# A GRU scan: the candidate summed from two halves of its bank, and input products spread evenly over the steps

**Profiler page.** How to read it: one execution, slowest core, us unless ns; L and a number is a source line. 1 busy time by engine, 2 the same in 40 slices (tenths; PEclk the granted TensorE clock), 3 DMA queues, 4 the chain that set the end, 5 groups by cost and what they waited for, 6 DMA issues and landing times.

```text
span 1041.4 us, 49306 instructions
## 1 busy us (share of the span) xinstructions
PE 1036.1 (99%) x21386; PEld 956.5 (92%) x21386; DVE 860.2 (83%) x2859; ACT 761.1 (73%) x1789; POOL 0.2 (0%) x4
## 2 busy tenths in 40 slices
PE   9999999999999999999999999999999999999998
PEld 4577999999999999999999999999999999999998
DVE  6978888888888898888988888888888887776665
ACT  6877777776777777767777777777777677665666
POOL 0000000000000000000000000000000000000000
PEclk9999999999999999999999999999999999999999
DMA  9312211101111001111011110011110100000001
GB/s 327 114 63 64 83 54 44 42 4 43 43 43 43 23 24 42 44 43 43 7 39 43 43 43 24 23 43 43 43 44 12 34 23 23 23 24 24 24 4 44
DMA packets 38488, 47.33 MB, mean 45 GB/s; under 512 B 2176, under 2 KB 34048, under 8 KB 37888
## 3 DMA queue, kind: packets, MB, share of 16 engines
q1 hardware_dynamic: 38000, 44.12, 12.6%
q10 hardware_dynamic: 272, 0.07, 0.0%
HBM read 27.40 MB, written 16.78 MB: 42 GB/s over the span
## 4 chain that ended last, share of the span: by engine, by line
PE 98%; DVE 1%; ACT 0%; issue 0%; DVEq 0%
PE acc L1323 41%; PE x_acc L1237 34%; PE acc L1331 14%; PE x_acc L1127 8%; PE x_acc L1258 1%; ACT gate L570 0%; PE acc L1251 0%; DVE gate L1020 0%; DVE q_full L1027 0%; DVE q_split L1009 0%; PE x_acc L1245 0%; DVE q_split L1025 0%; DVE sum_a L933 0%; DVE x_lo L873 0%; DVE gate L1038 0%
## 5 line engine op out<-in xcount | busy, mean ns | idle before, releaser
L1237 PE MATMUL x_acc<-x_hi,win_hi 128*128 128x256 f16 x1092 | 297.7, 273 | 0.0
L1237 PE MATMUL x_acc<-x_lo,win_hi 128*128 128x256 f16 x1092 | 297.6, 273 | 0.0
L1237 PE MATMUL x_acc<-x_hi,win_lo 128*128 128x256 f16 x1092 | 297.6, 273 | 0.0
L576 ACT ACTIVATE gate<-acc,unscale 128x128 f32<-128x128 f32 (+1 forms) x467 | 148.8, 368 | 103.8 <-PE acc L1323 102.2
L1323 PE MATMUL acc<-q_split,wrec_hi 128*128 128x64 f16 x5088 | 204.8, 193 | 0.1
L570 ACT ACTIVATE gate<-gate,unscale 128x128 f32<-128x128 f32 (+1 forms) x233 | 98.6, 444 | 136.3 <-DVE gate L1038 80.8
L1323 PE MATMUL acc<-h_split,wrec_lo 128*128 128x64 f16 x4096 | 180.2, 193 | 0.4 <-DVE h_split L1082 0.4
L1323 PEld LDWEIGHTS acc<-q_split,wrec_hi 128*128 128x128 f16 x5088 | 172.7, 98 | 0.4 <-DVE q_split L1009 0.4
L1331 PE MATMUL acc<-h_split,wrec_hi 128*128 128x128 f16 x2608 | 172.4, 219 | 0.2 <-DVE h_split L1009 0.2
L536 ACT ACTIVATE x_part<-x_acc,bias,part_unscale 128x256 f32<-128x256 f32 x312 | 155.1, 565 | 17.8 <-PE x_acc L1237 17.7
L1323 PEld LDWEIGHTS acc<-h_split,wrec_lo 128*128 128x128 f16 x4096 | 155.1, 98 | 5.4 <-issue 0.6
(11 more groups left out here) (144 smaller groups left out, 1435.7 us busy)
## 6 DMA issues: line engine op xcount, KB each, us to landing
out_dram<-x_blk SPq DMA_DIRECT2D x30, 512.0 KB, 3.2
x_blk<-x_dram SPq DMA_DIRECT2D x24, 512.0 KB, 4.0
x_blk<-x_dram SPq DMA_DIRECT2D x3, 1024.0 KB, 8.0
x_part<-wz_dram SPq DMA_DIRECT2D x4, 256.0 KB, 5.9
x_part<-wh_dram SPq DMA_DIRECT2D x4, 256.0 KB, 5.9
x_part<-wr_dram SPq DMA_DIRECT2D x1, 1024.0 KB, 10.2
x_part<-wz_dram SPq DMA_DIRECT2D x1, 1024.0 KB, 12.4
x_part<-wh_dram SPq DMA_DIRECT2D x1, 1024.0 KB, 15.4
```

Source lines behind the costliest of these rows:

```text
L576: nc.scalar.activation(gate[g][:, half, :], acc[g][:, half, :], func, scale=unscale[:, g:g + 1]).then_inc(gate_ready[g], 1)
L1237: mm = nc.tensor.matmul(in_halves(x_acc[bank][:])[:, j], weights[g][:, slot_w, k, j * P:(j + 1) * P], in_halves(values[m % 2][:, slot_x, : ...
```

**Old kernel.**

| | before |
|---|---|
| time, median of 3 runs | 1042.85 us (1042.57 to 1042.98) |
| span of the profiled execution | 1041.4 us |
| TensorE matmul (PE) busy | 1036.1 us, 99% |
| VectorE (DVE) busy | 860.2 us, 83% |
| ScalarE (ACT) busy | 761.1 us, 73% |
| PE in the chain that ended last | 98% |
| granted TensorE clock, mean | 1.000 |

**Task.**

```python
def step(h, inp):
    x_t, prop = inp
    comb = jnp.concatenate([x_t, h], axis=-1)
    z = jax.nn.sigmoid(comb @ Wz + bz)
    r = jax.nn.sigmoid(comb @ Wr + br)
    comb2 = jnp.concatenate([x_t, r * h], axis=-1)
    h_cand = jnp.tanh(comb2 @ Wh + bh)
    h_new = (1.0 - z) * h + z * h_cand
    h_next = jnp.where(prop, jnp.tanh(h_new @ Wp + bp), h_new)
    return (h_next, h_new)
...
x = x + scan(step)      # 128 steps, batch 64, width 512; prop every 4th step
```

**Change tried.** In six of eight steps of each block within `JOINT` (all without a propagation), C's hi by hi and hi by lo products become one matmul of 128 columns, VectorE adds the two halves of C's bank, ScalarE's tanh reads the sum, and C's bank is seeded with half of the input part in both halves. The 252 input products of a block are no longer given out as whole stages but by number, 30 a step and 36 in the two steps with a propagation, so that a stage can be divided between two steps. Up to 4 of them stand between C's lo-weight products and its joint ones.

```diff
+JOINT_CANDIDATE_AT = (0, 1, 2, 4, 5, 6)
+WITHIN_C = 4
-STAGES_AT = [((), (0, 1)), ((), (2, 3, 4)), ((), (5, 6)), ((7, 8), (9,)), ((), (10, 11, 12)), ((), (13, 14)), ((), (15, 16, 17)), ((18, 19), (20,))]
+SPREAD = (30, 30, 30, (24, 36), 30, 30, 30, (24, 36))
...
+        def ended(begin, stop):
+            return range(begin // PER_GROUP, stop // PER_GROUP)
...
+        def ahead_of_c(t):
+
+            begin = seven_fill_of(t)[0]
+            ahead = begin + (AHEAD_OF_C if joint_reset(t) else 0)
+            return ahead, min(ahead + WITHIN_C, begin - begin % PER_GROUP + PER_GROUP) if joint_candidate(t) else ahead
...
-                if t < T - 1:
+                if joint_candidate(t):
+                    squash_sums(C, ACT.Tanh, candidate_summed, 2 * candidates_before(t), HALVES)
+                elif t < T - 1:
                     squash(C, ACT.Tanh, t, HALVES)
...
-                    for n in stages_last:
+                    for n in ended(seven_first, seven_last):
                         read_stage(m + 1, n)
...
+                if joint_candidate(t):
+                    dve.wait_ge(product_done[C], t + 1)
+                    for half in HALVES:
+                        nc.vector.tensor_reduce(flat(gate[C][:, half]), acc_bank[C][:, :, half].rearrange("p n k b -> p (k b) n"), AX_X,
+                                                ALU.add).then_inc(candidate_summed, 1)
 
                 dve.wait_ge(gate_ready[Z], t + 1)
...
-                for n in stages_of(t)[0] + stages_of(t)[1]:
+                for n in ended(seven_fill_of(t)[0], seven_fill_of(t)[2]):
                     if ORDER[n][1] in (5, 6):
                         end_quarter(m + 1, n)
...
+            def sevenths(m, begin, stop):
+
+                for n in range(begin // PER_GROUP, (stop + PER_GROUP - 1) // PER_GROUP):
+                    stage(m, n, max(begin - PER_GROUP * n, 0), min(stop - PER_GROUP * n, PER_GROUP))
...
                 rec(C, wrec_lo, q_split, LOW, 0, into=into)
-                rec(C, wrec_hi, q_split, LOW, 0, into=into)
+                if not joint_candidate(t):
+                    rec(C, wrec_hi, q_split, LOW, 0, into=into)
                 pe.wait_ge(q_hi_ready, 2 * t + 2)
                 rec(C, wrec_lo, q_split, HIGH, 0, into=into)
-                rec(C, wrec_hi, q_split, HIGH, 0, into=into)
+                if not joint_candidate(t):
+                    rec(C, wrec_hi, q_split, HIGH, 0, into=into)
+                else:
+                    sevenths(m + 1, ahead, within)
...
-                if t < T - 1:
+                if joint_candidate(t):
+                    rec_both(C, q_split, LOW)
+                    pe.wait_ge(q_lo_ready, 2 * t + 2)
+                    rec_both(C, q_split, HIGH).then_inc(product_done[C], 1)
+                elif t < T - 1:
...
-                for n in stages_last:
-                    stage(m + 1, n, AHEAD_OF_C if joint_reset(t) and n == (stages_first + stages_last)[0] else 0)
+                    sevenths(m + 1, within, seven_last)
```

More of the change, by code:

```diff
@@ L38 @@
 JOINT = range(16, 109)
-AHEAD_OF_C = 4
+JOINT_CANDIDATE_AT = (0, 1, 2, 4, 5, 6)
+WITHIN_C = 4
 SQUARES_AT = (0, 1, 2, 3)
@@ L134, in fill_of, with seven_fill_of @@
         return first, (first + issued(t) + 1) // 2, issued(t)
-    def stages_of(t):
+    def seven_fill_of(t):
         m, s = divmod(t, BLOCK)
-        return STAGES_AT[s] if m + 1 in SEVEN else ((), ())
+        if m + 1 not in SEVEN:
+            return 0, 0, 0
+        first, share = sum(max(of) if isinstance(of, tuple) else of for of in SPREAD[:s]), SPREAD[s]
+        return (first, first + share[0], first + share[1]) if isinstance(share, tuple) else (first, first, first + share)
+    def ended(begin, stop):
+        return range(begin // PER_GROUP, stop // PER_GROUP)
     def sevens(m, g):
@@ L290, in gru_kernel @@
         seed_scale = sb("seed_scale", [P, 4])
-        half_seed_scale = sb("half_seed_scale", [P, 2])
+        half_seed_scale = sb("half_seed_scale", [P, GATES])
         x_pow2 = sb("x_pow2", [P, 2])
@@ L358, in gru_kernel @@
         half_seed_scale_ready, reset_summed, update_summed = sem("half_seed_scale_ready"), sem("reset_summed"), sem("update_summed")
+        candidate_summed = sem("candidate_summed")
         keep_ready, new_ready = sem("keep_ready"), sem("new_ready")
@@ L362, in gru_kernel @@
         p_hi_ready, p_lo_ready = sem("p_hi_ready"), sem("p_lo_ready")
-        out_ready, kept_x_ready = sem("out_ready"), sem("kept_x_ready")
+        out_ready = sem("out_ready")
         def propagates(t):
@@ L374, in joint_reset, with joint_candidate, candidates_before @@
             return joint(t) and t % BLOCK in JOINT_RESET_AT
+        def joint_candidate(t):
+            return joint(t) and t % BLOCK in JOINT_CANDIDATE_AT
         def resets_before(t):
             return sum(joint_reset(step) for step in range(t))
+        def candidates_before(t):
+            return sum(joint_candidate(step) for step in range(t))
+        def ahead_of_c(t):
+            begin = seven_fill_of(t)[0]
+            ahead = begin + (AHEAD_OF_C if joint_reset(t) else 0)
+            return ahead, min(ahead + WITHIN_C, begin - begin % PER_GROUP + PER_GROUP) if joint_candidate(t) else ahead
         def props_before(t):
@@ L564, in split_rec, with squash_sums @@
                     nc.scalar.activation(wrec_hi[g][:, rows], stage_rec[g][:, rows], ACT.Copy, scale=scale[:, g:g + 1]).then_inc(wrec_hi_ready[g], 1)
-            def squash_sums(g, summed, count, halves):
+            def squash_sums(g, func, summed, count, halves):
                 for n, half in enumerate(halves):
                     act.wait_ge(summed, count + n + 1)
-                    nc.scalar.activation(gate[g][:, half], gate[g][:, half], ACT.Sigmoid, scale=unscale[:, g:g + 1]).then_inc(gate_ready[g], 1)
+                    nc.scalar.activation(gate[g][:, half], gate[g][:, half], func, scale=unscale[:, g:g + 1]).then_inc(gate_ready[g], 1)
             def squash(g, func, count, halves):
@@ L595, in seed @@
                 added = x_part[t // BLOCK % 2][:, g, :, t % BLOCK, :]
-                if g == Z and joint(t) or g == R and joint_reset(t):
+                if g == Z and joint(t) or g == R and joint_reset(t) or g == C and joint_candidate(t):
                     act.wait_ge(half_seed_scale_ready, 1)
@@ L689, in _ @@
                 first, middle, last = (n // PER_GROUP for n in fill_of(t))
-                stages_first, stages_last = stages_of(t)
+                seven_first, seven_middle, seven_last = seven_fill_of(t)
                 wsum_gate, wsum_place = wsum_of(t)
@@ L695, in _ @@
                 if joint_reset(t):
-                    squash_sums(R, reset_summed, 2 * resets_before(t), HALVES)
+                    squash_sums(R, ACT.Sigmoid, reset_summed, 2 * resets_before(t), HALVES)
                 else:
@@ L713, in _ @@
                 if joint(t):
-                    squash_sums(Z, update_summed, JOINT.index(t), WHOLE)
+                    squash_sums(Z, ACT.Sigmoid, update_summed, JOINT.index(t), WHOLE)
                 else:
@@ L744, in _ @@
                         seed_behind(n, late, t + 1)
-                    for n in stages_first:
+                    for n in ended(seven_first, seven_middle):
                         read_stage(m + 1, n)
@@ L751, in _ @@
                         seed_behind(n, late, t + 1)
-                    for n in stages_last:
+                    for n in ended(seven_middle, seven_last):
                         read_stage(m + 1, n)
@@ L1049, in _ @@
                 if t == JOINT[0] - 2:
-                    nc.vector.tensor_scalar(half_seed_scale[:], seed_scale[:, R:Z + 1], 0.5, None, ALU.mult).then_inc(half_seed_scale_ready, 1)
+                    nc.vector.tensor_scalar(half_seed_scale[:], seed_scale[:, R:C + 1], 0.5, None, ALU.mult).then_inc(half_seed_scale_ready, 1)
+                if joint_candidate(t):
[3 more added lines that the diff above has]
+                                                ALU.add).then_inc(candidate_summed, 1)
                 dve.wait_ge(gate_ready[Z], t + 1)
@@ L1060, in _ @@
                     nc.vector.scalar_tensor_tensor(out=last_x, in0=keep[:], scalar=h_unscale, in1=last_x, op0=ALU.mult,
-                                                   op1=ALU.subtract).then_inc(kept_x_ready, 1)
+                                                   op1=ALU.subtract).then_inc(keep_ready, 1)
                     for n, half in enumerate(HALVES):
@@ L1064, in _ @@
                         nc.vector.tensor_tensor(new[:, half, :], gate[C][:, half, :], gate[Z][:, half, :], ALU.mult).then_inc(new_ready, 1)
-                    dve.wait_ge(kept_x_ready, 1)
+                    dve.wait_ge(keep_ready, T + 1)
                     for n, half in enumerate(HALVES):
@@ L1225, in wait_stage, with stage @@
                     pe.wait_ge(c22_out, count)
-            def stage(m, n, begin=0, stop=PER_GROUP):
```

(27 more changed lines are left out.)

**Estimate beforehand.** The prediction took TensorE's issue time, without a gap where the change acts, to set the pace. It summed 1042.85 - 2.5 (matmuls) + 56 + 3 (waits) + 10 (reduces) to about 1109 us, 1088 to 1126 in 8 of 10 cases.

**After the run.** New time over old: 1.0676, so slower.

The changed kernel took 1113.55 us (median of four runs, 1112.36 to 1114.53) against 1042.91 us: 1.0676 times as long, 95% interval 1.0662 to 1.0689, or 70.6 us more. The profiled execution has a span of 1112.2 us, 70.8 us above that of before.

What follows compares the result with a forecast made beforehand.

Steps and rivals of the forecast that it cites:

- The gain is only 0.03 us a step: C's matmuls on TensorE: replacing 32 of 64 columns by 16 of 128 saves some 2.5 us over 70 steps.
- Two stages begin in the step whose reading they need: Step 0's third stage waits for ScalarE's copy; in step 2 half of (R, 7) waits for VectorE's end of (R, 6).
- They cost 1.6 and 3.1 us a block, 56 us, and 3 us in the block before: TensorE idles 1.6 us in step 0, 3.1 in step 2: 56 us over 12 blocks, some 3 us before them.
- The reduces cost 10 us besides, in steps 4 to 6: VectorE, little idle there, gets 0.76 us more in each of steps 4 to 6: 0.8 us a block, 10 us.
- Nothing else: The sum held only the matmul saving, the two waits and the reduces: 1042.85 - 2.5 + 56 + 3 + 10 us.
- The other side, about 1040 us, if neither reading is late: Products in hand cover both readings, only the matmul saving is left; chance of faster by over 0.2% 0.03, within 0.2% 0.02.

Runs made afterwards that it cites:

- the even spread alone: Changed kernel with no step having a joint candidate, so no new reduces, input products still spread evenly: 1075.93 us, 1.0314 of the kernel before.
- the joint candidate alone: Changed kernel with input products given out as whole stages again, as in the kernel before, joint matmuls and reduces kept: 1060.38 us, 1.0167 of the kernel before.

**Why the prediction was right, and where its terms missed.**

The main cause of the 70.6 us: by giving out input products by number, the change lets two stages of each block begin in the very step in which another engine, late in its own step, reads the bank that they need; TensorE, which works in program order, stands still until then. Over the kernel that is 50.6 us of gaps: 32.8 for VectorE's reading of the bank of (R, 6), the sixth of the seven products of the reset gate's inputs, and 17.8 for ScalarE's copy of the bank of the first. Exchanging two stages so that the first pair is no longer in one step took the kernel from 1113.6 to 1074.5 us, and moving the copy ahead of two seeds from there to 1061.5 us, with everything else of the change kept.

- *The gain is only 0.03 us a step, since 16 matmuls of 128 columns cost nearly as much as 32 of 64.* It held: in the changed kernel C's sixteen matmuls of 64 columns and sixteen of 128 start over 0.47 and 0.89 us, 1.36 us, against 48 of 64 columns at 29 ns, 1.40 us. The Trainium skill, "TensorE: Matmul & The Clock Gate", section "Back-to-back issue gap", gives about 81 ns a matmul of 128 columns for a sustained stream with weight loads, and N/2.4 + 2.5 ns for an isolated one, which by estimate makes 55.8 ns. These traces show 56 ns in a stream with new weights for every matmul; the measurement decides.
- *Two stages begin in the step whose reading they need.* Both waits are there, at the named places, one for each block.
- *They cost 1.6 and 3.1 us a block, 56 us, and 3 us in the block before.* The terms were somewhat too large: 1.41 and 2.54 us in a middle block, 48.6 us over the twelve blocks and 2.0 us in the one before them. What failed is that I added the whole time of the reduces to the lateness behind C and left C in its place. Four input products (0.44 us) now stand inside C, so C takes longer. In step 0 it is 1.83 us from C's first matmul to the first product behind it, before 1.43; of the 0.67 us of the two reduces only 0.24 reached the copy, which ended 3.10 us behind C, before 2.86, and not 3.3. In step 2 something else came to it. There C had taken 1.64 us before, with a pause of 0.24 us in it, against 1.81 now, and ended at 319.24; VectorE had this idle time and this start of `keep`, the old `h` weighted by Z, which now stands behind the reduces:
```profile
318.41 0.49 DVE L1009 TENSOR_TENSOR q_split<-q_full,q_split 128x128 f16<-128x128 f32 x2 [0.26 <-DVE q_full L1027]
...
320.09 0.42 DVE L1053 SCALAR_TENSOR_TENSOR keep<-gate,h_odd 128x256 f32<-128x256 f32 x1
```
With C longer and the idle time gone, the reduces start 0.36 us behind C's end, where `keep` had started 0.85 us behind it; what made that idle time is not shown. The end of (R, 6) came 4.23 us behind C, before 4.07, and not 4.8.
- *The reduces cost 10 us besides, in steps 4 to 6.* The size was too small and the place partly wrong: TensorE waits for q, the reset gate's product with `h` that C takes, in step 5 (0.42 us in most blocks) and in step 2 (0.36 us), 9.7 us in all. To that come shorter waits in steps 1, 4 and 6, where C's joint matmuls start 0.13 us late (0.24 us behind the product before them instead of 0.11), 4.6 us over 35 steps, and waits for q of 0.18 us in step 7, 2.2 us. With the even spread alone, without the reduces, only one wait for q is left, of 0.3 us. With the two stages exchanged and the copy moved, 18.3 us over the kernel before remained: chiefly these waits, some 16 us, and 3.6 us at the copy, less the saving.
- *Nothing else.* Here a term was missing: the clock fell four times, 6.8 us. The gaps were put at 59 us and measured 50.6; the term of the reduces was too small by some 6 us, and that of the clock, 6.8 us, was left out. These cancel but for 5 us, so it is partly luck that the sum of 1109 us is so close to the measured time.
- *The other side, about 1040 us, if neither reading is late.* It fails by the same waits; even with the two stages exchanged and the copy moved, so that the first reading is in time and the second nearly, the kernel takes 1061.5 us, because VectorE, with the reduces in its queue, hands over q later.

**What to carry to other kernels.**

Where an engine in program order fills its waits with work from a list, a finer division of the list moves work across the points at which other engines hand buffers back; go through the list and look, for every item that moved, who frees its buffer and where in that engine's step this stands. A reading that was a step ahead and cost nothing becomes a wait, here of 1.4 and 2.5 us a block. And a reduce that saves the busiest engine 0.04 us a step is no gain if its 0.75 us stand in the chain that this engine waits for.

**What the runs showed of the hardware.**

The granted clock fell in the changed kernel, which it did not in the kernel before until the end of the program. Windows of the changed kernel in which it fell (core time, busy time of each engine, granted clock, DMA share and GB/s):
```profile
180.00:184.00 4.00, 1.87 (x19) 1.43 (x17) 3.90 (x18) 3.42 (x8) 0.00 (x0) 0.96 0.01 2
184.00:188.00 4.00, 4.00 (x64) 4.00 (x63) 0.89 (x4) 0.95 (x3) 0.00 (x0) 0.62 0.00 0
204.00:208.00 4.00, 4.00 (x78) 4.00 (x75) 0.83 (x4) 1.23 (x4) 0.00 (x0) 0.57 0.01 4
...
480.00:484.00 4.00, 4.00 (x77) 4.00 (x75) 0.93 (x5) 1.33 (x4) 0.00 (x0) 0.58 0.02 4
...
756.00:760.00 4.00, 4.00 (x77) 3.94 (x76) 0.47 (x3) 0.87 (x3) 0.00 (x0) 0.64 0.01 4
760.00:764.00 4.00, 4.00 (x77) 3.82 (x75) 3.79 (x14) 3.10 (x8) 0.00 (x0) 0.94 0.02 4
```
What is missing to 1.00 adds up to 1.69 windows of 4 us, 6.8 us. TensorE's rows in the first of them show the lower level, 1.2 of 2.4 GHz:
```profile
183.12 0.27 PE L1271 MATMUL x_acc<-x_hi,win_hi 128*128 128x256 f16 x1 [2.13 <-ACT x_acc L570]
...
185.16 1.90 PE L1365 MATMUL acc<-h_split,wrec_hi 128*128 128x128 f16 x16
186.85 0.51 PE L1357 MATMUL acc<-h_split,wrec_lo 128*128 128x64 f16 x8
```
Sixteen matmuls of 128 columns took 1.69 us instead of the 0.90 us of the full clock. By the clock's own record the four falls began at 183.66, 204.14, 480.62 and 757.10 us. All came at most 1.4 us behind the end of one of the long gaps: one of the twelve in step 0 (2.40 us from start to start, the longest of them), three of the thirteen in step 2 (2.74 us and twice 2.65). The other 21 gaps had none, among them seven of 2.65 us and one of 2.99, so length alone does not tell which one does. With the two stages exchanged (1074.5 us), one fall is left, behind the same gap of step 0; with the copy moved too, with the spread alone and with the joint candidate alone, where no gap is over 2.1 us, there is none before the program's end. The Trainium skill, "TensorE: Matmul & The Clock Gate", section "What's actually happening", says that a monitor of how busy TensorE has lately been sets its clock, with half rate as the state after idling. These rows agree so far as all four falls came behind an idle gap; why the other 21 gaps brought none, they leave open.
